# Branch mixes of a recurrent layer: one matmul at a time, or four row groups together

## The diff under test

In the prologue and the middle turns the mixes of w, k, r and v, which came one branch after the other with other work between them, are issued as one block that goes round the four row groups and writes four banks. The mix of g is cut into two halves of 128 tokens, whose weights are held twice, on two row groups, and which write two banks. The two decay matmuls are halved in the same way: the first as two column tiles, the second as two row tiles; so is the g part of z. Turn 0 keeps its mixes of w, k, r and v one by one. Banks are assigned anew, waits follow the new banks, and the second decay matmul of turn 0 moves behind the output projection.

```diff
...
+TH = TG // 2
...
 MIXES = ["w", "k", "r", "v", "g"]
 
 Z_BANK = 5
-MIX_BANK = {"w": 6, "k": 1, "r": 0, "v": 7, "g": 5}
-MIX_BANK_EARLY = {"w": 6, "k": 5, "r": 7, "v": 6, "g": 5}
-DEC1_BANK = 6
-DEC2_BANK = 0
-PROJ_BANK = {"k": 1, "r": 4, "v": 5, "g": 6}
-LEVEL_PAIR = [3, 0]
-DIAG_PAIR = 0
-WARM_BANK = 3
+MIX_BANK = {"w": 6, "k": 1, "r": 0, "v": 4}
+MIX_BANK_EARLY = {"w": 6, "k": 5, "r": 7, "v": 6}
+MIX_G_BANKS = slice(6, 8)
+DEC1_BANK = 5
+DEC2_BANKS = slice(3, 5)
+PROJ_BANK = {"k": 1, "r": 0, "v": 5, "g": 6}
+LEVEL_PAIR = [0, 3]
+DIAG_PAIR = 3
+WARM_BANK = 2
+WARM_BANK_LAST = 3
 NEAR = 5
-KT_BANK = 1
+KT_BANK = 3
...
-        w2g = sb("w2g", [DMIX, C])
+        w2g = sb("w2g", [2 * DMIX, C])
         dw1 = sb("dw1", [P, CH, DDEC])
-        dw2 = sb("dw2", [DDEC, C])
+        dw2 = sb("dw2", [2 * DDEC, C])
...
-        ztg = sb("ztg", [DMIX, TG])
-        tdec = sb("tdec", [DDEC, TG])
+        ztg = sb("ztg", [2 * DMIX, TH])
+        tdec = sb("tdec", [2 * DDEC, TH])
...
+        def by_half(banks, c):
+            return psum[:, banks, c * TH:(c + 1) * TH]
...
-            act.dma_start(w2g[:], d["w2g"]).then_inc(L["w2"], 16)
-            act.dma_start(dw2[:], d["dw2"]).then_inc(L["dw"], 16)
+            for h_ in range(2):
+                act.dma_start(w2g[h_ * DMIX:(h_ + 1) * DMIX], d["w2g"]).then_inc(L["w2"], 16)
+            for h_ in range(2):
+                act.dma_start(dw2[h_ * DDEC:(h_ + 1) * DDEC], d["dw2"]).then_inc(L["dw"], 16)
...
-                nc.scalar.activation(ztg[:], bank[Z_BANK][0:DMIX, TG:2 * TG], ACT.Tanh).then_inc(z_tanh, 1)
+                nc.scalar.activation(ztg[:], bank[Z_BANK][0:2 * DMIX, TG:TG + TH], ACT.Tanh).then_inc(z_tanh, 1)
...
-                nc.scalar.activation(tdec[:], bank[DEC1_BANK][0:DDEC, 0:TG], ACT.Tanh).then_inc(dec1_tanh, 1)
+                nc.scalar.activation(tdec[:], bank[DEC1_BANK][:, 0:TH], ACT.Tanh).then_inc(dec1_tanh, 1)
...
-                    last = nc.scalar.activation(edec[:, c], half(DEC2_BANK, c), ACT.Exp, bias=vcol("decay", c))
+                    last = nc.scalar.activation(edec[:, c].rearrange("p (h t) -> p h t", h=2), by_half(DEC2_BANKS, c), ACT.Exp,
+                                                bias=vcol("decay", c))
...
-                    last = nc.vector.scalar_tensor_tensor(mixed[:, i % 2, c], half(banks[MIXES[i]], c),
-                                                          vcol("maa_" + MIXES[i], c), xx[:, c], ALU.add, ALU.mult)
+                    to, of = mixed[:, i % 2, c], xx[:, c]
+                    if MIXES[i] == "g":
+                        to, of = (t.rearrange("p (h t) -> p h t", h=2) for t in (to, of))
+                        mix_of = by_half(MIX_G_BANKS, c)
+                    else:
+                        mix_of = half(banks[MIXES[i]], c)
+                    last = nc.vector.scalar_tensor_tensor(to, mix_of, vcol("maa_" + MIXES[i], c), of, ALU.add, ALU.mult)
...
-                    last = nc.tensor.matmul(bank[Z_BANK][0:DMIX, TG:2 * TG], w1[:, c, P:P + DMIX], xxx[:, c],
-                                            start=c == 0, stop=c == CH - 1)
+                    for h_ in range(2):
+                        last = nc.tensor.matmul(bank[Z_BANK][h_ * DMIX:(h_ + 1) * DMIX, TG:TG + TH], w1[:, c, P:P + DMIX],
+                                                xxx[:, c, h_ * TH:(h_ + 1) * TH], start=c == 0, stop=c == CH - 1)
                 last.then_inc(z_psum, 1)
-            def mix(g, i, early=False):
+            def mix_part(g, n, c, banks):
+                lo, hi = PART[n] * DMIX, (PART[n] + 1) * DMIX
+                return nc.tensor.matmul(half(banks[n], c), w2[lo:hi, c * P:(c + 1) * P], zt[lo:hi, :], start=True, stop=True,
+                                        tile_position=(lo, 0))
+
+            def mix_early(g, i):
+
                 n = MIXES[i]
-                f = PART[n]
-                banks = MIX_BANK_EARLY if early else MIX_BANK
                 if i == 0:
                     pe.wait_ge(z_tanh, g + 1)
-                    if early:
-                        pe.wait_ge(g_ready, 1)
-                elif early and n == "v":
+                    pe.wait_ge(g_ready, 1)
+                elif n == "v":
                     pe.wait_ge(mixed_ready, 5 * g + 1)
-                elif early and n == "g":
-                    pe.wait_ge(mixed_ready, 5 * g + 2)
-                elif n == "k" and not early:
-                    wait_last(pe, kT_ready, g)
-                elif n == "r" and not early:
-                    wait_last(pe, S_ready, 2 * g)
-                elif n == "v":
+                for c in range(CH):
+                    last = mix_part(g, n, c, MIX_BANK_EARLY)
+                last.then_inc(mix_psum, 1)
+
+            def mix_four(g):
+
+                pe.wait_ge(z_tanh, g + 1)
+                wait_last(pe, kT_ready, g)
+                wait_last(pe, S_ready, 2 * g)
+                for c in range(CH):
+                    for n in MIXES[0:4]:
+                        last = mix_part(g, n, c, MIX_BANK)
+                        if c == CH - 1:
+                            last.then_inc(mix_psum, 1)
+
+            def mix_g(g, early=False):
+
+                if early:
+                    pe.wait_ge(wd_ready, 3)
+                    pe.wait_ge(mixed_ready, 5 * g + 4)
+                else:
+                    pe.wait_ge(mixed_ready, 5 * g + 1)
                     wait_last(pe, res2_ready, g)
-                lo, hi = (0, DMIX) if n == "g" else (f * DMIX, (f + 1) * DMIX)
-                for c in range(CH):
-                    w, zz = (w2g, ztg) if n == "g" else (w2, zt)
-                    last = nc.tensor.matmul(half(banks[n], c), w[lo:hi, c * P:(c + 1) * P], zz[lo:hi, :], start=True,
-                                            stop=True, tile_position=(lo, 0))
+                for c in range(CH):
+                    for h_ in range(2):
+                        lo, hi = h_ * DMIX, (h_ + 1) * DMIX
+                        last = nc.tensor.matmul(psum[:, MIX_G_BANKS, c * TH:(c + 1) * TH][:, h_], w2g[lo:hi, c * P:(c + 1) * P],
+                                                ztg[lo:hi, :], start=True, stop=True, tile_position=(lo, 0))
                 last.then_inc(mix_psum, 1)
             def dec1(g, early=False):
                 pe.wait_ge(xm_ready, 5 * g + 1)
                 if early:
-                    pe.wait_ge(mixed_ready, 5 * g + 4)
-                for c in range(CH):
-                    last = nc.tensor.matmul(bank[DEC1_BANK][0:DDEC, 0:TG], dw1[:, c], xm["w"][:, c], start=c == 0,
-                                            stop=c == CH - 1)
+                    pe.wait_ge(mixed_ready, 5 * g + 2)
+                for c in range(CH):
+                    for h_ in range(2):
+                        last = nc.tensor.matmul(bank[DEC1_BANK][h_ * DDEC:(h_ + 1) * DDEC, 0:TH], dw1[:, c],
+                                                xm["w"][:, c, h_ * TH:(h_ + 1) * TH], start=c == 0, stop=c == CH - 1)
                 last.then_inc(dec1_psum, 1)
             def dec2(g):
                 pe.wait_ge(dec1_tanh, g + 1)
-                pe.wait_ge(mixed_ready, 5 * g + 3)
-                for c in range(CH):
-                    last = nc.tensor.matmul(half(DEC2_BANK, c), dw2[:, c * P:(c + 1) * P], tdec[:], start=True, stop=True)
+                pe.wait_ge(mixed_ready, 5 * g + 4)
+                wait_last(pe, S_ready, 2 * g)
+                for c in range(CH):
+                    for h_ in range(2):
+                        lo, hi = h_ * DDEC, (h_ + 1) * DDEC
+                        last = nc.tensor.matmul(by_half(DEC2_BANKS, c)[:, h_], dw2[lo:hi, c * P:(c + 1) * P], tdec[lo:hi],
+                                                start=True, stop=True)
                 last.then_inc(dec2_psum, 1)
...
             def diagonal(g):
...
+                wait_last(pe, nT_ready, g)
...
                 Ln = LEVELS[n]
                 if n == 0:
                     pe.wait_ge(r_ready, g + 1)
-                    wait_last(pe, nT_ready, g)
...
                 if i == 2:
                     pe.wait_ge(mixed_ready, 5 + 3)
+                elif i == 3:
+                    pe.wait_ge(mixed_ready, 5 + 5)
...
                 elif not last:
-                    pe.wait_ge(mixed_ready, 5 * r + 4)
+                    pe.wait_ge(mixed_ready, 5 * r + 5)
...
                         elif n <= 4:
-                            mix(1, n - 1, early=True)
+                            mix_early(1, n - 1)
...
                     channels(1, "k", k_psum)
-                    dec2(1)
-                    mix(1, 4, early=True)
+                    mix_g(1, early=True)
                     norm_transpose(0)
                     channels(1, "r", r_psum)
                     loaded("W_o")
                     w_o(0, add_x=True)
+                    dec2(1)
                     v(1)
...
                     down(g, 1, 0, 3)
-                    mix(g + 1, 0)
-                    down(g, 1, 3, 5)
```

(25 more changed lines are left out.)

## What the kernel has to compute

```
xx  = shifted - hidden
xxx = hidden + xx * time_maa_x
z   = tanh(xxx @ time_maa_w1).reshape(T, 5, 32)
mix = einsum('tfd,fdc->ftc', z, time_maa_w2)          # five branches
x_n = hidden + xx * (time_maa_n + mix_n)              # n in w, k, v, r, g
r, k, v = x_r @ W_r.T, x_k @ W_k.T, x_v @ W_v.T
g   = silu(x_g @ W_g.T)
w   = exp(-exp(tanh(x_w @ decay_w1) @ decay_w2 + time_decay))
# per head: out_t = r_t (u k_t v_t^T + S);  S = k_t v_t^T + diag(w_t) S
x   = layernorm(x + (groupnorm(out) * g) @ W_o.T)
# then Hadamard-rotated gated FFN with W_up, W_gate, W_down, and
x   = layernorm(x + ffn(x))
```

## Baseline

| what | value |
|---|---|
| median of 3 runs | 247.48 us (247.14 to 248.69) |
| profiled execution: its time, its span | 250.26 us, 248.4 us |
| TensorE matmul busy | 232.6 us, 94% |
| VectorE busy | 149.3 us, 60% |
| ScalarE busy | 86.2 us, 35% |
| GpSimd busy | 75.9 us, 31% |
| mean granted TensorE clock | 0.947 |

### Profiler output for the unedited kernel

How to read it: one execution, slowest core, us unless ns; L and a number is a source line. 1 busy time by engine, 2 the same in 40 slices (tenths; PEclk the granted TensorE clock), 3 DMA queues, 4 the chain that set the end, 5 groups by cost and what they waited for, 6 DMA issues and landing times.

```text
span 248.4 us, 4531 instructions
## 1 busy us (share of the span) xinstructions
PE 232.6 (94%) x1644; PEld 191.5 (77%) x1644; DVE 149.3 (60%) x332; ACT 86.2 (35%) x225; POOL 75.9 (31%) x82
## 2 busy tenths in 40 slices
PE   7899999999979999999979999999899889999992
PEld 5568568487749899977758999877679889868992
DVE  2279898934445885534947963548659743355433
ACT  2127500135651235231562235214542245103520
POOL 1170044735830123233610233055201323111541
PEclk9999975699995899997999999999999999999997
DMA  6806600000020000000030000000110000000101
GB/s 192 334 0 246 243 0 4 0 0 0 4 85 0 0 3 4 1 0 0 3 127 0 0 0 0 0 0 0 44 41 3 1 3 1 3 0 0 42 3 42
DMA packets 4928, 8.86 MB, mean 36 GB/s; under 512 B 592, under 2 KB 3248, under 8 KB 4528
## 3 DMA queue, kind: packets, MB, share of 16 engines
q1 hardware_dynamic: 4496, 8.39, 9.4%
q10 hardware_dynamic: 416, 0.25, 0.4%
HBM read 7.60 MB, written 1.05 MB: 35 GB/s over the span
## 4 chain that ended last, share of the span: by engine, by line
issue 40%; PE 37%; POOL 10%; DVE 9%; ACT 2%; POOLq 1%; DVEq 0%; ACTq 0%
PE bank L1163 9%; PE bank L1061 6%; POOL h_lo L388 5%; PE bank L1014 4%; PE bank L986 2%; PE bank L1174 2%; PE bank L949 2%; DVE wdec L698 2%; PE bank L1130 1%; PE bank L1114 1%; POOL grs L366 1%; DVE qk L691 1%; PE bank L959 1%; PE bank L1040 1%; POOL x_g L359 1%
## 5 line engine op out<-in xcount | busy, mean ns | idle before, releaser
L388 POOL TENSOR_TENSOR h_lo<-h,h_hi 128x256 fp32r<-128x256 f32 x32 | 23.4, 735 | 75.4 <-ACT h_hi L560 75.4
L1061 PEld LDWEIGHTS bank<-qk 64*128 64x128 f32 x448 | 31.1, 210 | 9.1 <-DVE qk L691 3.6
L1061 PE MATMUL bank<-qk 64*128 64x64 f32 x448 | 34.6, 299 | 2.3 <-DVE qk L691 1.5
L691 DVE TENSOR_TENSOR qk<-qk,wdec 128x512 f32<-128x512 f32 x28 | 25.3, 905 | 12.4 <-PE bank L1061 11.8
L545 ACT ACTIVATE sg<-bank,wsu 128x256 f32<-128x256 f32 x32 | 15.2, 474 | 48.1 <-PE bank L1163 48.1
L657 DVE SCALAR_TENSOR_TENSOR mixed<-bank,vec,xx 128x256 f32<-128x256 f32 x40 | 17.2, 476 | 15.9 <-PE bank L986 15.5
L829 DVE SCALAR_TENSOR_TENSOR h<-bank,wsu,sg 128x256 f32<-128x256 f32 x32 | 15.3, 478 | 14.9 <-ACT sg L545 14.9
L1163 PE MATMUL bank<-xh_hi,wu_lo 128*128 128x256 f32 x64 | 20.7, 324 | 0.2 <-DVE xh_lo L822 0.2
L1174 PE MATMUL bank<-wd_hi,h_lo 128*128 128x256 f32 x64 | 19.8, 309 | 0.0
L706 DVE COPY_PREDICATED A<-const,bank 128x512 f32<-128x512 uint32 x20 | 18.7, 936 | 0.0
L1174 PE MATMUL bank<-wd_hi,h_hi 128*128 128x256 f32 x64 | 18.5, 289 | 0.0
(11 more groups left out here) (135 smaller groups left out, 506.3 us busy)
## 6 DMA issues: line engine op xcount, KB each, us to landing
wdownT<-wdown_dram SPq DMA_DIRECT2D x1, 1024.0 KB, 6.8
wup<-wup_dram SPq DMA_DIRECT2D x1, 1024.0 KB, 6.6
wgate<-wgate_dram SPq DMA_DIRECT2D x1, 1024.0 KB, 9.6
xtok<-xtok_dram SPq DMA_DIRECT2D x4, 256.0 KB, 3.2
xT<-xT_dram SPq DMA_DIRECT2D x3, 257.0 KB, 3.6
out_dram<-outs SPq DMA_DIRECT2D x3, 256.0 KB, 2.2
const<-const_dram SPq DMA_DIRECT2D x1, 417.0 KB, 7.4
xT<-xT_dram SPq DMA_DIRECT2D x1, 256.0 KB, 3.4
```

What stands on the lines that cost most here:

```text
L388: nc.gpsimd.tensor_tensor(hs[1][:, it], h[:, it % HB], hs[0][:, it].bitcast(F32), ALU.subtract).then_inc(hl_ready, 1)
L691: nc.vector.tensor_tensor(late_q_early_k, late_q_early_k, w, ALU.mult).then_inc(qk_scaled, 1)
L1061: last = nc.tensor.matmul(bank[LEVEL_PAIR[n % 2] + e][:, a * Q:a * Q + HALF].rearrange("p (b l) -> p b l", l=Ln), k[lo:hi, c, j * Q:(j + 1 ...
```

## On the chip

The kernel now needs 3.2% less time.

| what | before | after |
|---|---|---|
| median of 4 runs each | 248.08 us (247.14 to 250.47) | 244.03 us (240.09 to 251.44) |
| ratio to before, 95% interval | | 0.9675 [0.9583, 0.9767] |
| profiled execution: its time, its span | 250.26, 248.4 us | 247.16, 245.3 us |
| TensorE matmul busy | 232.6 us, 94% | 222.7 us, 91% |
| mean granted TensorE clock | 0.947 | 0.950 |

The kernel is faster. The ratio leaves out the two runs of the changed kernel at the lowest mean granted clock (247.16 us at 0.950, 251.44 us at 0.931); its other runs took 240.1 to 240.9 us, so the forecast of 241.0 us was close.

The account below looks back on a forecast made before the run. The prediction took TensorE, busy for 94% of the span, to bound the kernel. Two middle turns give 5.4 us, the prologue about 0.8 and turn 0 0.3, in sum 6.5 us: 241.0 us, range 238.3 to 244.8.

Parts of the forecast that it names:

- Four row groups overlap: Middle turns: four mixes on different row groups are 16 records at about 0.063 us each, about 1.0 us.
- Halves: Middle turns: g in halves takes about 0.5 us; both decay matmuls and z's g part save 1.5 us if column tiles overlap.
- what TensorE saves in a middle turn mostly reaches the end: Middle turns: TensorE waits for little but y, 1.29 us, so most of the 3.5 us saved a turn arrives.
- 0.8 us taken off: Middle turn: deduction because VectorE's chain starts no earlier relative to the mixes, g waits for the residual, y's wait grows.
- 2.7 us: Gain of one middle turn: 3.5 us saved on TensorE less 0.8 us; two middle turns give 5.4 us.
- Mis-sized: the prologue: Prologue: the change gives about 0.8 us before VectorE bounds it.
- The lowering of the clock that was feared behind new waits: Waits before g and y lower the clock; three slices at 0.6 eat 6 us: 250 us; slower by over 1% 0.06.
- Open: turn 0: Turn 0 keeps its single mixes and ends waiting for GpSimd; a gain of 0.3 us.

## Afterwards

### Why the prediction was right, and where a step of it failed

**The time.** 241.0 us was forecast; the runs behind the ratio took 240.1 to 240.9. The main cause is in the two middle turns, 2.36 us each at the full clock (51.66 to 49.30 us): with the mixes of w, k, r and v issued as one block, VectorE no longer waits between them and begins to work on the mix of r earlier. With the block alone undone the middle turns took 51.3 us again, so it carries 1.96 of the 2.36 us; the other 0.4 us is the halved g part of z (the product from which the mixes are made), for with all halves undone the turns took 49.7 to 49.8 us.

**Four row groups overlap.** Forecast: 16 records at about 0.063 us each, 1.0 us for four mixes. Measured: 1.08 us, where one mix alone took 1.06. The Trainium skill, in "TensorEngine Tiling (Array Packing)", section Theoretical Speedup, gives up to 4 times for a small dimension of at most 32. The trace agrees: four times 1.06 us in 1.08 is 3.9 times. For the overlap the mixes need not go round the row groups, only stand next to each other: in the prologue of the kernel before, w, k and r came one branch after the other and took 1.09 us for all three, up to the filler behind them:

```profile
9.50 1.15 PE L986 MATMUL bank<-zt,w 32*128 32x256 f32 x12
10.59 1.13 PE L949 MATMUL bank<-w 128*128 128x256 f32 x4
```

So in a middle turn the block may gain by the place of the four mixes, ahead of what stood between them, as much as by their overlap. No run separates the two.

**Halves.** Forecast: cut into two halves on separate tiles, the mix of g, the two decay matmuls and the g part of z would take 0.5 us each, with the column tiles overlapping too. Measured on TensorE: 0.64, 0.59, 0.65 and 0.57 us, against about 1.0 before. A step of the right kind, each about 0.1 us short.

**The step that failed: what TensorE saves in a middle turn mostly reaches the end.** TensorE was busy for 94% of the span and waited in a middle turn for little but y (the normalized output that it transposes; 1.29 us), so its savings were added up and 0.8 us taken off. But from the moment at which VectorE takes up the mix of r, it is VectorE's chain that leads to the y transpose: 10.63 us before and after, and 10.64 us without the block and with the decay matmuls whole. With the two decay matmuls alone made whole again TensorE did 0.83 us more per middle turn and the turns took 49.40 and 49.27 us, the same as with the halves: the wait for y just shrank from 1.16 to 0.33 us. The halves of g and of the decay bring nothing there. The reason given for the 0.8 us also missed what happened. It said that VectorE would start its chain no earlier relative to the mixes. Its start, at the mix of w, did come only 0.42 us earlier behind z (3.95 us instead of 4.37). But from there to the mix of r it now took 2.77 us instead of 4.72, because its waits of 0.49, 0.39 and 0.80 us for TensorE in between were gone. So the mix of r came 2.37 us earlier behind z, which is the whole gain. That 2.7 us was forecast and 2.36 came is luck in this part: on TensorE the shorter steps save about 3.1 us and not 3.5 (the five mixes 3.58 to 1.72, the three other halved steps about 0.41 each), and the 0.7 us that do not arrive are set by VectorE's chain, which the forecast did not have.

**Mis-sized: the prologue.** 0.8 us was forecast, bounded by VectorE; the prologue went from 23.33 to 21.4 and 21.5 us. Behind z the gain is 1.43 us (14.89 to 13.46): with the decay matmuls whole 0.83 us of it went, with the old order of the mixes 0.61 us. So there what TensorE saves does reach the end, and the order counts because the first decay matmul no longer waits 1.21 us for GpSimd. The other 0.4 to 0.5 us were gained up to the end of z.

**Not seen: the last turn.** The forecast counted nothing for it. It took 41.26 us before and 41.27 us with the block of the middle turns undone, both at a granted clock of 1.00, but 42.36 to 42.79 us at 0.96 in five profiles with the block. So 1.1 to 1.5 us go back there, with the lower clock. In all seven TensorE waits 1.17 us for VectorE at the last level of that turn; in the five with the block the granted clock then fell to 0.50 for some 3 us, in the two without it stayed at 1.00. Whether the block causes this was not tried. The lowering of the clock that was feared behind new waits thus came, but in another place and at a smaller price than the 6 us that would have made the kernel slower (three slices of 6.2 us at 0.6, put at 2 us each; 0.4 of 6.2 is 2.5).

**Open: turn 0.** 0.3 us was forecast. The same program took 50.29 and 56.99 us there in two profiles (before 50.46), so the change's own share cannot be told. One thing is new in turn 0 of all six profiles with the change or parts of it: TensorE waits 1.3 to 1.7 us in front of the transposes of `norm`, the normalized output of the recurrence, where it waited 0.23 us before. In two of the six these transposes ran at a lower granted clock, in the other four at 1.00, so what the wait costs stays open.

**The sum.** What the stages show is 4.7 us in the two middle turns and 1.8 to 1.9 in the prologue, less 1.1 to 1.5 in the last turn: 5.0 to 5.6 us. The fastest runs of the two kernels lie 7.05 us apart (247.14 and 240.09), and the ratio makes it 8.1. So 1.5 to 3 us of the gain are not located. Part may be the clock: in the profile of before the first middle turn took 55.93 us at a granted clock of 0.91, the second 51.66 at 1.00, while both ran at 1.00 in all six others. No run shows whether the change does that. So it is partly luck that the total came so near: the forecast had the middle turns 0.3 us each too high, the prologue 1.0 to 1.1 too low, and left out the last turn.

### What to carry to other kernels

A busy share of 94% does not make every saved microsecond of an engine count: measure the chain of the next engine between two fixed points, here from one mix to the y transpose, and if it has the same length before and after, only what moves its beginning counts. Small contractions on different row groups and in different banks are worth issuing together, ahead of what consumes them: here the consumer then ran without its gaps of 0.49, 0.39 and 0.80 us. Read such gains from stages at the full clock, since totals scatter by more than a per cent (the kernel before took 247.1 to 250.5 us).

### What the runs showed of the hardware

A VectorE multiply of two SBUF tensors of 512 elements a partition took 0.69 to 0.70 us when it began 0.11 us ahead of a GpSimd subtraction of about 5 us (in five profiles), and 4.70 and 4.71 us when it began 0.35 us behind it (in two). In the second case it ended only behind the subtraction (at 67.30 against 66.74 us), and TensorE waited 2.1 us for it. So a start half a microsecond later made this instruction four longer. In those two profiles the transposes of `norm`, which feed it, had taken 1.11 us instead of 0.65 to 0.66, at a granted clock of 0.67 and 0.54 in that microsecond. The Trainium skill, in "GPSIMD Engine Reference", section Specifications, says that GpSimd's SBUF interfaces are shared with VectorE, with contention for instructions with two SBUF inputs; the traces agree with that, and in all seven whichever of the two began first went ahead.

Column tiles overlap in fp32 as well: the first decay matmul, cut into two column tiles of half the tokens, took 0.59 us; whole, in the changed kernel, it took 1.01.
